# Norm statistics moved into the attentions, and a router that streams 512 tokens

## The edit

The statistics of the two mixtures' norms (mean, variance, and its power -0.5) are computed inside the attention that precedes each, one tile behind the last addition to that tile's residual; the last tiles' statistics follow the attention's last addition. `front` begins with the normalised tiles themselves. Its constants are loaded once, in the first attention. Two tiles are turned into one PSUM bank and copied out together. The logits are computed with the router weights standing (128x8) and 512 tokens moving, which gives them as 8x512; ScalarE copies that, and TensorE turns it back, 128 tokens at a time. VectorE normalises groups 0, 1 and 2, chooses for group 0, normalises group 3, and chooses for groups 1, 2 and 3.

```diff
--- before.py
+++ after.py
                                     vones[key:key + keys, 1, :, h, :]).then_inc(v_placed, 16)
+            norms.gpsimd(pool)
...
@@ -761,10 +764,79 @@
                     shift(p)
                 if i:
                     add_outputs(i - 1)
+                    norms.follow(dve, i - 1, lambda k: (x_out, k + 1))
                 for p in SHIFTED[i][1]:
                     shift(p)
                 normalise(i)
             add_outputs(TILES - 1)
+            norms.follow(dve, TILES - 1, lambda k: (x_out, k + 1))
+            norms.finish(dve, lambda k: (x_out, k + 1))
+
...
+class RouterConstants:
...
+    def load(self, sp):
+        I = self.I
+        for dst, src in ((self.Wr[0][:, :, :], I["L0_router"].rearrange("(c p) n -> p c n", p=P)),
+                         (self.Wr[1][:, :, :], I["L1_router"].rearrange("(c p) n -> p c n", p=P)),
+                         (self.br[:, :], I["L0_ffn_router_bias"].to_broadcast([P, NE])),
+                         (self.iota[:, :], I["iota"].to_broadcast([P, P])), (self.lane[:, :], I["lane"]), (self.before[:, :], I["before"])):
+            sp.dma_start(dst, src).then_inc(self.loaded[0], 16)
...
+class Norms:
+
+
+
+    def __init__(self, nc, ctx, name, xres, order):
+        self.nc, self.xres, self.order = nc, xres, order
+        sb = lambda n, s, d=F32: ctx.enter_context(nc.sbuf_tensor(f"{name}_{n}", s, d))
+        sem = lambda n: nc.alloc_semaphore(f"{name}_{n}")
+        self.stats, self.moments = sb("stats", [P, TILES, 6]), sb("moments", [P, TILES, 2])
+        self.variance, self.exponent, self.rstd = sb("variance", [P, TILES]), sb("exponent", [P, TILES]), sb("rstd", [P, TILES])
+        self.stats_done, self.moments_done, self.variance_done = sem("stats_done"), sem("moments_done"), sem("variance_done")
+        self.exponent_set, self.rstd_done = sem("exponent_set"), sem("rstd_done")
+
+    def follow(self, dve, k, finished):
+
+
+        v = self.nc.vector
+        if 0 <= k - 1 < TILES:
+            dve.wait_ge(*finished(k - 1))
+            v.bn_stats(self.stats[:, k - 1, :], self.xres[:, self.order[k - 1], :]).then_inc(self.stats_done, 1)
+        if 0 <= k - 2 < TILES:
+            dve.wait_ge(self.stats_done, k - 1)
+            v.bn_aggr(self.moments[:, k - 2, :], self.stats[:, k - 2, :]).then_inc(self.moments_done, 1)
+        if k >= 6 and (k - 2) % LN_GROUP == 0:
+            dve.wait_ge(self.moments_done, k - 2)
+            cols = slice(k - 2 - LN_GROUP, k - 2)
+            v.tensor_scalar(self.variance[:, cols], self.moments[:, cols, 1], LN_EPS, None, ALU.add).then_inc(self.variance_done, 1)
+
+    def finish(self, dve, finished):
+        for k in range(TILES, TILES + 3):
+            self.follow(dve, k, finished)
+
+    def gpsimd(self, pool):
+        g_ = self.nc.gpsimd
+        g_.memset(self.exponent[:, :], -0.5).then_inc(self.exponent_set, 1)
+        pool.wait_ge(self.exponent_set, 1)
+        for g in range(TILES // LN_GROUP):
+            pool.wait_ge(self.variance_done, g + 1)
+            cols = slice(g * LN_GROUP, (g + 1) * LN_GROUP)
+            g_.tensor_tensor(self.rstd[:, cols], self.variance[:, cols], self.exponent[:, cols], ALU.pow).then_inc(self.rstd_done, 1)
+
+    def normalise(self, dve, t, out):
+        k = self.order.index(t)
+        dve.wait_ge(self.rstd_done, k // LN_GROUP + 1)
+        return self.nc.vector.tensor_scalar(out, self.xres[:, t, :], self.moments[:, k, 0:1], self.rstd[:, k:k + 1], ALU.subtract, ALU.mult)
...
-        exponent_set, rstd_done, dst_done = sem("exponent_set"), sem("rstd_done"), sem("dst_done")
+
+        turned = [ctx.enter_context(nc.psum_tensor(f"{name}_turned{i}", [P, 2, EC, P], F32)) for i in range(3)]
+        across = [ctx.enter_context(nc.psum_tensor(f"{name}_across{i}", [NE, BANK], F32)) for i in range(2)]
+        logitsT = sb("logitsT", [NE, 2, BANK])
+        dst_done, across_done, across_copied = sem("dst_done"), sem("across_done"), sem("across_copied")
         turned_done, copied = sem("turned_done"), sem("copied")
...
@@ -870,41 +938,51 @@
             load_weights(sp, 1)
             sp.wait_ge(rows_stored, 16 * TILES)
 
-        @block.gpsimd
-        def _(pool):
-            nc.gpsimd.memset(exponent[:, :], -0.5).then_inc(exponent_set, 1)
-            pool.wait_ge(exponent_set, 1)
-            for g in range(TILES // LN_GROUP):
-                pool.wait_ge(variance_done, g + 1)
-                cols = slice(g * LN_GROUP, (g + 1) * LN_GROUP)
-                nc.gpsimd.tensor_tensor(rstd[:, cols], variance[:, cols], exponent[:, cols], ALU.pow).then_inc(rstd_done, 1)
-
         @block.tensor
         def _(pe):
-            def logits_of(t):
-
-                g, k = divmod(t, LN_GROUP)
-                pe.wait_ge(copied, t + 1)
-                if k == 0 and g >= 2:
-                    pe.wait_ge(logits_read, g - 1)
+            def turn(h):
+
+                pe.wait_ge(dst_done, 2 * h + 2)
+                if h >= 3:
+                    pe.wait_ge(copied, h - 2)
+                for k in range(2):
+                    for c in range(EC):
+                        ins = nc.tensor.transpose(turned[h % 3][:, k, c, :], xn[:, 2 * h + k, c * P:(c + 1) * P], ident[:, :])
+                ins.then_inc(turned_done, 1)
+
+            def logits_across(g):
+                pe.wait_ge(copied, 2 * g + 2)
+                if g == 0:
+                    pe.wait_ge(*constants_loaded)
+                if g >= 2:
+                    pe.wait_ge(across_copied, g - 1)
                 for c in range(EC):
-                    ins = nc.tensor.matmul(pl[g % 2][:, k, 0:NE], xnT[:, c, t * P:(t + 1) * P], Wr[:, c, :],
+                    ins = nc.tensor.matmul(across[g % 2][:, :], Wr[:, c, :], xnT[:, c, g * BANK:(g + 1) * BANK],
                                            start=c == 0, stop=c == EC - 1)
+                ins.then_inc(across_done, 1)
+
+            def logits_back(g):
+                pe.wait_ge(across_copied, g + 1)
+                if g:
+                    pe.wait_ge(logits_read, g)
+                for k in range(LN_GROUP):
+                    ins = nc.tensor.transpose(pl[:, g * LN_GROUP + k, :], logitsT[:, g % 2, k * P:(k + 1) * P], ident[0:NE, 0:NE])
                 ins.then_inc(logits_done, 1)
 
-            for t in range(TILES):
-                pe.wait_ge(dst_done, t + 1)
-                if t >= 4:
-                    pe.wait_ge(copied, t - 3)
-                for c in range(EC):
-                    ins = nc.tensor.transpose(turned[t % 4][:, c, :], xn[:, t, c * P:(c + 1) * P], ident[:, :])
-                ins.then_inc(turned_done, 1)
-                if t == 2:
-                    pe.wait_ge(*constants_loaded)
-                if t >= 2:
-                    logits_of(t - 2)
-            logits_of(TILES - 2)
-            logits_of(TILES - 1)
+            for h in range(4):
+                turn(h)
+            logits_across(0)
+            turn(4)
+            turn(5)
+            logits_across(1)
+            logits_back(0)
+            turn(6)
+            turn(7)
+            logits_across(2)
+            logits_back(1)
+            logits_across(3)
+            logits_back(2)
+            logits_back(3)
             pe.wait_ge(masks_done, TILES // LN_GROUP)
             m = M[:, :, :].rearrange("p s e -> p (s e)")
             for k in range(WINDOW):
@@ -927,14 +1005,33 @@
                 nc.scalar.activation(rows_iota[:, rows, :], iota[:, rows].unsqueeze(2).to_broadcast([P, P // 4, HALF_SLOTS]),
                                      ACT.Copy).then_inc(iota_done, 1)
 
-            for t in range(TILES):
-                act.wait_ge(turned_done, t + 1)
-                nc.scalar.activation(xnT[:, :, t * P:(t + 1) * P], turned[t % 4][:, :, :], ACT.Copy).then_inc(copied, 1)
-                if t == 4:
-                    act.wait_ge(*constants_loaded)
-                    nc.scalar.activation(earlier[:, :], before[:, :], ACT.Copy).then_inc(iota_done, 1)
-                if 5 <= t < 9:
-                    constant(t - 5)
+            def copy(h):
+                act.wait_ge(turned_done, h + 1)
+                nc.scalar.activation(xnT[:, :, 2 * h * P:(2 * h + 2) * P].rearrange("p c (k n) -> p k c n", k=2), turned[h % 3][:, :, :, :],
+                                     ACT.Copy).then_inc(copied, 1)
+
+            def copy_logits(g):
+                act.wait_ge(across_done, g + 1)
+                if g >= 2:
+                    act.wait_ge(logits_done, g - 1)
+                nc.scalar.activation(logitsT[:, g % 2, :], across[g % 2][:, :], ACT.Copy).then_inc(across_copied, 1)
+
+            for h in range(4):
+                copy(h)
+            act.wait_ge(*constants_loaded)
+            nc.scalar.activation(earlier[:, :], before[:, :], ACT.Copy).then_inc(iota_done, 1)
+            copy_logits(0)
+            copy(4)
+            constant(0)
+            copy(5)
+            copy_logits(1)
+            constant(1)
+            copy(6)
```

(109 more changed lines are left out.)

## What the kernel has to compute

```python
def _layernorm(x, axis=-1, eps=1e-05):
    m = jnp.mean(x, axis=axis, keepdims=True)
    v = jnp.var(x, axis=axis, keepdims=True)
    return (x - m) / jnp.sqrt(v + eps)

x = x + _L0_xattn_ref(_layernorm(x), ctx_1024, ctx_1024, ...)
x = x + _L0_ffn_ref(_layernorm(x), ...)
x = x + _L1_xattn_ref(ctx_1024, _layernorm(x), mask_BxS2_bf1, ...)
x = x + _L1_ffn_ref(_layernorm(x), ...)

# layer 0's router (layer 1's: the same with xt @ Wg, and no bias)
logits = flat @ router_weight.T + router_bias          # 2048x256 @ 256x8
scores = jax.nn.softmax(logits, axis=-1)
topk_w, topk_idx = jax.lax.top_k(scores, 2)
```

## The kernel as it stood

| | |
|---|---|
| median of 3 runs | 2088.03 us (2079.23 to 2088.3) |
| the profiled execution, its own time | 2091.59 us |
| its span | 2089.8 us |
| TensorE busy | 1902.3 us (91%), mean granted clock 0.94 |
| VectorE / ScalarE busy | 1327.6 us (64%) / 1021.7 us (49%) |
| layer 0: attention's last instruction ends / `front` begins | 252.16 us / 253.41 us |
| layer 0: first tile turned / last logits on TensorE / first expert block's transpose | 257.95 / 279.20 / 304.57 us |
| layer 1: `front` begins / first tile turned / first expert block's transpose | 1716.77 / 1721.31 / 1767.79 us |
| layer 1: last load of down weights issued / landed and waited for | 1762.05 / 1780.7 us |
| GpSimd's power for a group of four `rstd` columns | 1.19 us each |
| VectorE: one `bn_stats` / one `bn_aggr` / one normalised tile | 411 / 153 / 406 ns |
| TensorE and VectorE busy in the 10 us from 1680, still attention of layer 1 | 10.00 and 8.24 us |

### Profiler output for the unedited kernel

One profiled execution on the slowest core, in us unless ns is written; L12 is line 12 of the kernel. 1 busy time (PEld: TensorE's weight loads), 2 busy tenths in 40 slices (PEclk: granted clock), 3 DMA queues, 4 the chain that ended last, 5 costly groups with the idle time before them and its releaser, 6 DMA issues. The chain is left out here.

```text
span 2089.8 us, 40145 instructions
## 1 busy us (share of the span) xinstructions
PE 1902.3 (91%) x13658; PEld 1650.8 (79%) x13659; DVE 1327.6 (64%) x2970; ACT 1021.7 (49%) x1761; POOL 610.5 (29%) x542
## 2 busy tenths in 40 slices
PE   6999859999579999999999999999999985999994
PEld 3778749999468888888888888888788864899994
DVE  5444246677667877887787778878777875222223
ACT  3554325555245555655555556555555542444441
POOL 3000013333243432343234323432443201222220
PEclk8999859999689999999999999999999995999997
DMA  6232181111333212321231123213311209111114
GB/s 209 90 139 83 66 312 39 48 48 43 111 72 72 54 39 53 72 50 28 68 72 45 36 65 72 47 30 71 73 42 32 65 31 351 43 38 37 35 35 133
DMA packets 94780, 159.31 MB, mean 76 GB/s; under 512 B 23565, under 2 KB 55945, under 8 KB 92814
## 3 DMA queue, kind: packets, MB, share of 16 engines
q1 hardware_dynamic: 84414, 134.42, 22.9%
q0 software_dynamic: 7888, 20.54, 3.3%
q10 hardware_dynamic: 2304, 2.10, 0.3%
HBM read 71.57 MB, written 32.41 MB: 50 GB/s over the span
## 5 line engine op out<-in xcount | busy, mean ns | idle before, releaser
L1919 ACT ACTIVATE a_prob<-a_slot,a_npeak 128x848 f32<-128x848 f32 x256 | 248.4, 970 | 204.3 <-DVE a_npeak L1980 204.0
L1785 PE MATMUL a_slot<-a_KHL,a_QHL 128*128 128x424 f32 (+1 forms) x1536 | 299.7, 344 | 13.0 <-DVE a_probT L2001 11.2
L1978 DVE TENSOR_REDUCE a_part_peak<-a_slot 128x2 f32<-128x848 f32 x256 | 265.5, 1037 | 39.2 <-PE a_slot L1785 38.8
L1932 ACT ACTIVATE a_probT<-a_slot 128x640 f32<-128x640 f32 x256 | 180.6, 705 | 198.2 <-PE a_slot L1794 149.0
L1810 PE MATMUL a_po<-a_probT,a_V 128*64 128x256 f32 (+1 forms) x2304 | 276.8, 385 | 0.0
L1785 PEld LDWEIGHTS a_slot<-a_KHL,a_QHL 128*128 128x128 f32 x1536 | 236.7, 190 | 40.1 <-issue 13.3
L1794 PE MATMUL a_slot<-ident,a_prob 128*128 128x128 f32 x2048 | 266.3, 273 | 0.0
L2010 DVE CUSTOM_DVE_ANT_0 a_masked<-a_prob,a_maskr,a_latent_sum 128x253 f32<-128x253 f32 x256 | 182.9, 715 | 101.7 <-ACT a_prob L1921 86.9
L1794 PEld LDWEIGHTS a_slot<-ident,a_prob 128*128 128x128 f32 x2048 | 233.8, 141 | 8.5 <-issue 0.2
L1810 PEld LDWEIGHTS a_po<-a_probT,a_V 128*64 128x64 f32 (+1 forms) x2304 | 153.7, 136 | 83.3 <-issue 7.2
L1735 PEld LDWEIGHTS a_side<-a_W,a_latT 128*128 128x128 f32 x1536 | 196.0, 198 | 23.9 <-issue 10.8
(11 more groups left out here) (321 smaller groups left out, 3033.2 us busy)
## 6 DMA issues: line engine op xcount, KB each, us to landing
a_KHL<-a_KT SPq DMA_DIRECT2D x128, 256.0 KB, 4.4
a_QHL<-a_QT SPq DMA_DIRECT2D x128, 128.0 KB, 2.3
m_up<-_L_ffn_gate_up_proj_dram SPq DMA_DIRECT2D x8, 1024.0 KB, 10.4
m_up<-in_L_ffn_W_dram SPq DMA_DIRECT2D x8, 1024.0 KB, 9.1
m_down<-in_L_ffn_W_dram SPq DMA_DIRECT2D x8, 1024.0 KB, 12.6
a_prob_dram<-a0p_zeros SPq DMA_DIRECT2D x4, 1632.0 KB, 10.6
a_dist_dram<-a_dist SPq DMA_DIRECT2D x4, 1632.0 KB, 5.3
a_band_prob<-a_prob_dram SPq DMA_DIRECT2D x4, 1632.0 KB, 6.9
```

Source lines behind the costliest of these rows:

```text
L1785: ins = t_.matmul(out[:, i * BANK:i * BANK + hi - lo], q, KHL[:, pair.parity, h, part, lo:hi], start=part == 0, stop=part == 1)
L1919: a_.activation(prob[:, u % 2, 0:2 * CUT].rearrange("p (n k) -> p n k", n=2), two_banks(slot[u % 2]), ACT.Exp, bias=bias, accum_out=latent ...
L1932: a_.activation(probT[:, u // 4 % 2, HALF:KT_TILES, h, u % 2 * P:(u % 2 + 1) * P], slot[u % 2][:, HALF * P:KT_TILES * P].rearrange("p (t q ...
L1978: v.tensor_reduce(part[:, 0:2], two_banks(slot[u % 2]), AX.X, ALU.max).then_inc(part_peaked, 1)
```

## A guess before measuring

TensorE was taken to pace the two routing stages up to the last choice, its clock deciding. 7 us saved there against perhaps 2 us of attention gave 2083 us, 8 times in 10 between 2069 and 2097.

## Timing with the edit

The kernel needs nearly the same time, 0.32% less.

With the change the kernel takes 2080.38 us (median of 16 runs, 2074.07 to 2086.15), against 2088.10 us before (16 runs, 2079.23 to 2092.81). The ratio is 0.9968 with a 95% interval of 0.9957 to 0.9979, so 6.7 us less by the ratio (4.4 to 9.0). The profiled execution has a span of 2084.4 us against 2089.8, 5.4 us less.

The account below looks back on a forecast made before the run.

Parts of the forecast that it names:

- the last choice about 3.5 us sooner: End of each routing stage: with the clock back at full, the last choice ends about 3.5 us earlier per layer.
- the attention's 2 us: Attention: VectorE, at 8.24 of 10 us, also carries the statistics of 16 tiles, costing perhaps 2 us.
- The head of the stage: Last addition to first transpose: about 3.8 us after the change against 5.8 before, some 2 us saved per layer.
- the old stage at 22.5 us of passes: Old routing stage on TensorE: 32 transposes and 64 loads of 128 columns at the half clock, 22.5 us.
- The clock came back during the first 512-column product: Routing stage: the first 512-column passes bring TensorE's full clock back about 6 us into the stage.
- the gap while group 3 waits for choice 0: Middle of the routing stage: TensorE's gap there was expected not to lose the regained full clock.
- The down weights of layer 1: Layer 1: the last down weights are issued at the routing stage's end, so they follow along when it ends earlier.

## Afterwards

### Why the prediction was right in its time and wrong in its account

The forecast was 2083 us within 2069 to 2097: the last choice about 3.5 us sooner in each routing stage, less 2 us that the statistics would cost the attention. Measured were 2080.38 us and 0.9968 (0.9957 to 0.9979): the time and the direction held. That they held is in part luck. In the profiles the last choice came only 1.8 and 1.5 us sooner instead of 7 us in all, the attention's 2 us did not appear, and about 3 us of the measured 6.7 are in no stretch compared here; these misses offset one another.

**The main cause of the measured gain is the removal of the statistics from the routing stages, not the streamed router.** With the statistics moved and the old router kept, the kernel took 2078.73 us, a ratio of 0.9956 (0.9938 to 0.9973). With the streamed router and the statistics left in the stage it took 2087.09 us, a ratio of 1.0000 (0.9986 to 1.0014). The change also loads the router's constants only once, and both of these kernels kept that; its share was not measured by itself. But the full change (0.9957 to 0.9979) differs from the second kernel in the statistics alone, and the two intervals do not touch.

**The head of the stage was forecast 2 us shorter in each layer; it is 0.65 and 1.6 us shorter.** The forecast's own terms add to 3.6 us, which it rounded to 3.8: 0.76 for the last statistics, 1.19 for GpSimd's power, 1.25 between two stages, 0.41 for one normalised tile. In layer 0 the stretch from the attention's last addition to the first transpose is 5.15 us. The last statistics take 1.16 us (two tiles, not one, are still to do), the way from the power's recorded end into the stage 2.1 us, and TensorE waits 0.79 us for two tiles, as the change turns two together; the power was right. In layer 1 the way from the power's recorded end into the stage takes 1.5 us, against 1.6 from the last addition before, so the 2.1 us are not a cost that the power always brings; what sets them is open. The Trainium skill, Perfetto Trace Analysis, section on GPSIMD engine instructions, says that a GpSimd span in a profile should be taken as unreliable. So where the power really ends, in the 3.1 us from its recorded start to VectorE's first tile in layer 0, the trace does not show.

**A saving was left out: the old TensorE sequence did not only work, it waited.** The forecast set the old stage at 22.5 us of passes, with the loads of the standing operand and the transposes one behind the other. In the trace they overlap in part: with the statistics moved and the old router kept, TensorE goes from its first transpose to its last logits without a wait in 19.3 us (255.04 to 274.32 us). Before, the stage held a 1.68 us wait for group 2 besides, because VectorE had put the statistics of a later group and a choice ahead of it. With the statistics gone this wait is gone: from the first transpose to the last choice it is then 21.06 us, against 23.02 and 22.84, all at the half clock.

**The clock came back during the first 512-column product, as forecast, about 5 us into the stage, but the forecast that the gap while group 3 waits for choice 0 would not lose it failed in both layers.** In layer 0 the granted clock rose to 1.0 there (0.80 between 260 and 262 us, 1.0 between 262 and 264). TensorE then stood 2.56 us, until VectorE had chosen the experts of group 0 and then normalised the four tiles of group 3, and between 268 and 270 us the clock was 0.50 although TensorE was busy all the time. Eight transposes took 1.97 instead of 1.10 us, the next product 2.44 us in layer 0 and 3.58 us in layer 1, instead of 1.88. So the last choice came 1.8 and 1.5 us sooner, not 3.5. With group 3 normalised ahead of choice 0, and nothing else altered, the clock stayed at 1.0 once it had risen, the last choice came 5.7 and 6.9 us sooner than in the kernel before, and the kernel took 2075.54 us (0.9951, 0.9936 to 0.9967). The Trainium skill, TensorE: Matmul & The Clock Gate, section on HAM oscillation, tells of a kernel in which TensorE waited for a DMA between groups of products and its clock was throttled again in each wait, so that the next group started cold. The trace agrees for this wait, which is one for VectorE, with the numbers above.

**So where did the streaming's gain go?** The streamed sequence is not less work for TensorE. A group of four tiles costs the old router 4.8 us at the half clock (19.3 / 4). The streamed one needs 1.97 us for the transposes and 3.5 for the product at the half clock, and 1.09 and 1.88 at the full one, with 0.41 us more for turning the logits back. So it pays only through the clock, and the order of VectorE's list took part of that back. In the profiles the full change's last choice is 0.7 us (layer 0) and 1.7 us (layer 1) later than with the statistics moved and the old router kept. Whether this makes the full change slower than that kernel is open, as the intervals of the two overlap. It is as open whether the streamed router with group 3 normalised first (0.9951) beats the old router with the statistics moved (0.9956).

**The down weights of layer 1 were said to follow the stage's end; they do only in part.** In the full change the wait for them ended 2.0 us sooner than before, but the block behind it took 6.73 us instead of 5.47, so that 0.7 us were left at the first down product. With group 3 normalised first they were issued sooner, but TensorE waited 5.99 us for them, against 3.85 before, and the block behind ran at the half clock. There the loads, not the routing, set the start: of 6.9 us gained up to the last choice 3.9 were left at the first down product.

**The 2 us that the attentions were to lose are not seen.** From layer 0's first down product to the end of layer 1's attention the kernels with the statistics there take 1394.2 to 1395.3 us, those without 1395.7 and 1395.8. Layer 0's attention can't be compared in this way, as its length moved between the profiles for another reason, told below.

**Open.** With the statistics moved and the old router kept, the two stages are 2.5 and 3.2 us shorter up to the last choice, 5.7 in all, and the kernel 9.2 (interval 5.6 to 12.9). In its one profile a further 3.4 us were gained behind the last choice, most of it in layer 1, where the wait for the down weights was 1.77 us instead of 3.85 and the block behind took 3.84 us instead of 5.47, at a higher clock. One profile can't say whether that comes with the change or with the execution.

### What to carry to other kernels

Before rewriting the work of an engine that seems to be the pace of a stage, look for its waits inside the stage: taking 9 us of statistics off VectorE's list in each layer freed TensorE without touching it, while a rewrite of TensorE's part brought nothing by itself, and even with the order of VectorE's list mended it is not shown to add to that. Where a rewrite counts on the granted clock, walk through the new order for any wait like the 2.56 us one here; producers' last pieces belong ahead of the consumers' first answers. And a shorter stage ahead of large loads pays only until the loads are the last to arrive.

### What the runs showed of the hardware that I had not expected

TensorE was busy without a break and yet stayed at the half clock. In the kernel with the statistics moved and the old router kept, its rows show it busy 15.00 of 15 us from 258 to 273 us, with transposes and products of 8 moving columns, at a granted clock of 0.50 throughout. In the streamed kernels the clock rose to 1.0 during the first 512-column product or right behind it.

```profile
258.00:273.00 15.00, 15.00 (x78) 15.00 (x77) 7.42 (x53) 7.10 (x18) 0.00 (x0) 0.50 1.02 394
```

The length of a wait alone did not tell whether the clock fell. It fell in or just behind each wait of 2.56 us for group 3, in the full change and in the kernel with the streamed router and the statistics left in the stage. In the latter's layer 1 TensorE waited longer than that for the down weights, and the clock stayed at 1.0 through the wait and behind it:

```profile
1772.33 3.84 PE L1254 MATMUL m1e_ph<-m1e_xT,m1e_w 128*128 128x128 f32 x32 [3.19 <-DMA m_down<-in_L_ffn_W_dram]
```

A small difference in a DMA's arrival went together with some 10 us of attention. In layer 0's attention TensorE waits once for rows on their way back from memory. In the kernel before, and in the one with the streamed router and the statistics left in the stage, the timelines of PE show:

```profile
128.81 0.65 PE L582 MATMUL a_pt<-ident,a_band_prob 128*102 128x128 f32 x4 [2.23 <-DMA a_band_prob<-a_prob_dram]
```

```profile
126.11 0.65 PE L584 MATMUL a_pt<-ident,a_band_prob 128*102 128x128 f32 x4 [1.34 <-DMA a_band_prob<-a_prob_dram]
```

Windows of the same two kernels:

```profile
120.00:140.00 20.00, 17.77 (x78) 13.62 (x77) 4.72 (x7) 10.70 (x16) 0.00 (x0) 0.83 0.62 210
```

```profile
120.00:140.00 20.00, 18.66 (x108) 14.69 (x107) 8.78 (x13) 11.64 (x17) 0.00 (x0) 1.00 0.78 280
```

With the wait of 2.23 us the clock fell (0.83 over the window), and so it did in the three other profiles, whose waits were 2.40, 2.43 and 3.07 us. With the wait of 1.34 us it did not, and this one profile's attention ended at 240.9 us, against 249.8 to 252.3 us in the four others. That the arrival decided this is not shown: the same profile kept 1.0 up to the attention's end, while the four others fell again between 190 and 210 us and between 230 and 240 us, where they do not wait for a DMA. The timed runs of every kernel here spread over 7 to 14 us, and a single profile must not be compared in its total with another; stretches counted from a common event can.
